# Layout of the pair weights in an edge-attention layer: two heads kept next to each other instead of in two separate halves

## The diff under test

The copy to `APART` no longer parts the two heads: it reads two neighbouring words of each 32-byte group and writes them next to each other. The two readers on VectorE take every second word of the result. Sizes, buffers, waits and the order of all instructions stay as they are.

```diff
-        APART = [x.rearrange("p (e n) -> p e n", e=2) for x in (EXPB[0:P, 0:2 * N], EXPB[0:P, 2 * N:4 * N], ATTRS[0:P, 0:2 * N])]
+        APART = [x.rearrange("p (n e) -> p n e", e=2) for x in (EXPB[0:P, 0:2 * N], EXPB[0:P, 2 * N:4 * N], ATTRS[0:P, 0:2 * N])]
...
-                        nc.scalar.copy(APART[j % 3], PAIRW[dt % 2][:, :, 2 * hp:2 * hp + 2].rearrange("p s e -> p e s")).then_inc(weights_apart, 1)
+                        nc.scalar.copy(APART[j % 3], PAIRW[dt % 2][:, :, 2 * hp:2 * hp + 2]).then_inc(weights_apart, 1)
...
-                            V.tensor_tensor_reduce(out=TS[i % NTS], in0=TS[i % NTS], in1=APART[(i // 2) % 3][:, i % 2, :], scale=1.0, scalar=0.0,
+                            V.tensor_tensor_reduce(out=TS[i % NTS], in0=TS[i % NTS], in1=APART[(i // 2) % 3][:, :, i % 2], scale=1.0, scalar=0.0,
...
-                                then(V.tensor_scalar(NEG[dt % 2] if dt else NEG0, APART[j % 3][:, 0, :], 0.0, MASK, ALU.is_equal, ALU.mult))
+                                then(V.tensor_scalar(NEG[dt % 2] if dt else NEG0, APART[j % 3][:, :, 0], 0.0, MASK, ALU.is_equal, ALU.mult))
```

## What the kernel has to compute

```python
qkv = (h @ Wqkv + bqkv).reshape(N, 3, H, DH)
q = qkv[:, 0] * D ** (-0.5)
k = qkv[:, 1]
v = qkv[:, 2]
logits = jnp.einsum('ehd,ehd->eh', q[src], k[dst])
a = logits + dist_attn + path_attn
mx = jax.ops.segment_max(a, dst, num_segments=N)
e = jnp.exp(a - mx[dst])
s = jax.ops.segment_sum(e, dst, num_segments=N)
sa = e / s[dst]
msg = v[src] * sa[:, :, None]
agg = jax.ops.segment_sum(msg, dst, num_segments=N).reshape(N, D)
```

## Baseline

| what | value |
|---|---|
| time, median of 3 runs | 1166.03 us (1165.9 to 1168.65) |
| the profiled execution's own time | 1168.53 us |
| its span, first to last instruction | 1166.7 us |
| mean granted TensorE clock | 0.971 of full |
| PE busy | 1048.1 us (90%) |
| DVE busy | 683.8 us (59%) |
| ACT busy | 566.6 us (49%) |
| POOL busy | 284.0 us (24%) |
| copies of pair weights (ACT L1277) in the chain that ended last | 2% on the page for EXPB buffers |

### Its profile

How to read it: one execution, slowest core, us unless ns; L and a number is a source line. 1 busy time by engine, 2 the same in 40 slices (tenths; PEclk the granted TensorE clock), 3 DMA queues, 4 the chain that set the end, 5 groups by cost and what they waited for, 6 DMA issues and landing times.

```text
span 1166.7 us, 15507 instructions
## 1 busy us (share of the span) xinstructions
PE 1048.1 (90%) x5833; PEld 764.3 (66%) x5833; DVE 683.8 (59%) x1286; ACT 566.6 (49%) x895; POOL 284.0 (24%) x237
## 2 busy tenths in 40 slices
PE   3899989799999999899999888879999888999894
PEld 2846557788877555589989666658998643444341
DVE  7755767866673568563445387758434662434344
ACT  2374544433344646263423599956332221766562
POOL 6103000045434555544410053320000050000004
PEclk9999999999999999999999989999999799999997
DMA  8996201133233121122227435132320775759935
GB/s 248 242 219 221 102 1 37 37 74 75 40 100 74 2 38 3 2 74 74 74 73 202 115 86 152 22 82 72 141 72 1 298 231 154 246 184 353 376 100 159
DMA packets 97480, 141.65 MB, mean 121 GB/s; under 512 B 47379, under 2 KB 47501, under 8 KB 96783
## 3 DMA queue, kind: packets, MB, share of 16 engines
q1 hardware_dynamic: 38798, 84.03, 21.1%
q0 software_dynamic: 49568, 40.52, 16.1%
q10 hardware_dynamic: 9042, 16.13, 4.4%
HBM read 111.57 MB, written 28.88 MB: 120 GB/s over the span
## 4 chain that ended last, share of the span: by engine, by line
PE 64%; DVE 13%; ACT 13%; issue 5%; DMA 2%; POOL 1%; SPq 1%; ACTq 1%; POOLq 0%; DVEq 0%
PE bank L487 18%; PE bank L758 14%; PE bank L476 5%; PE bank L858 5%; PE bank L555 4%; PE bank L579 3%; PE bank L561 2%; PE bank L872 2%; ACT EXPB L1277 2%; PE bank L785 2%; DMA EWS<-in_L_ffn_expert_w_dram 1%; PE bank L821 1%; ACT TRB L1290 1%; DVE st L1466 1%; DVE YLOW L1488 1%
## 5 line engine op out<-in xcount | busy, mean ns | idle before, releaser
L1038 POOL DMA_INDIRECT pair_table<-ATTRS,idx x80 | 172.4, 2155 | 299.8 <-DMA pair_table<-ATTRS,idx 186.6
L487 PE MATMUL bank<-YHIGH,WHIGH 128*128 128x314 f32 (+1 forms) x576 | 181.2, 315 | 13.0 <-DVE YLOW L1488 5.5
L487 PE MATMUL bank<-YLOW,WHIGH 128*128 128x314 f32 (+1 forms) x576 | 177.8, 309 | 0.0
L487 PE MATMUL bank<-YHIGH,WLOW 128*128 128x314 f32 (+1 forms) x576 | 177.7, 309 | 0.0
L487 PEld LDWEIGHTS bank<-YHIGH,WHIGH 128*128 128x128 f32 x576 | 110.4, 192 | 17.3 <-issue 11.0
L487 PEld LDWEIGHTS bank<-YLOW,WHIGH 128*128 128x128 f32 x576 | 110.3, 191 | 0.2
L487 PEld LDWEIGHTS bank<-YHIGH,WLOW 128*128 128x128 f32 x576 | 110.1, 191 | 0.0
L1314 ACT ACTIVATE ARENA<-bank,COLS 128x314 f32<-128x314 f32 (+1 forms) x96 | 49.7, 523 | 120.3 <-PE bank L487 120.3
L858 PE MATMUL bank<-EWS,ZB 128*64 x288 | 99.8, 490 | 2.1 <-ACT EW1B L1387 1.3
L758 PE MATMUL bank<-WHIGH,HTHIGH 128*125 128x512 f32 x240 | 96.0, 400 | 0.0
L758 PE MATMUL bank<-WLOW,HTHIGH 128*125 128x512 f32 x240 | 95.4, 397 | 0.0
(11 more groups left out here) (339 smaller groups left out, 2204.6 us busy)
## 6 DMA issues: line engine op xcount, KB each, us to landing
EWS<-in_L_ffn_expert_w_dram SPq DMA_DIRECT2D x16, 1536.0 KB, 13.2
W<-in_L_mix_W_dram SPq DMA_DIRECT2D x16, 1024.0 KB, 5.2
EWS<-in_L_ffn_expert_w_dram SPq DMA_DIRECT2D x16, 768.0 KB, 13.9
pair_table<-zero POOLq DMA_DIRECT2D x5, 2441.4 KB, 44.5
ARENA<-pair_table POOLq DMA_DIRECT2D x5, 2187.5 KB, 12.0
W<-in_L_gnn_W_dram SPq DMA_DIRECT2D x8, 1024.0 KB, 5.3
YT<-turn_rows ACTq DMA_DIRECT2D x34, 194.0 KB, 5.9
slot_in<-zero POOLq DMA_DIRECT2D x18, 256.0 KB, 6.8
```

Source lines behind the costliest of these rows:

```text
L487: ins = pe.matmul(b[:, 0:n], Wp[:, w, k, m * 128:(m + 1) * 128], X[:, k, n0:n0 + n], start=(k == 0 and i == 0), stop=(k == KD - 1 and i == 2))
L1038: pool.indirect_dma_start(out=pair_table[:, :], out_offset=bass.IndirectOffsetOnAxis(ap=idx[:, j:j + 1], axis=0), in_=VC[:, j, :], in_offs ...
```

## On the chip

The kernel now needs 0.79% less time.

The changed kernel takes 1157.65 us, the median of 5 runs (1155.23 to 1160.25), against 1166.03 before (5 runs, 1165.89 to 1168.65). The ratio is 0.9921, 95% interval 0.9899 to 0.9943: by it 9.2 us less, between 6.6 and 11.8 (the two medians lie 8.4 apart).

What follows compares the result with a forecast made beforehand. The prediction took ScalarE to bound the pair loop at 4.95 us a pair, then TensorE at 4.2 with losses. 16 x 0.75 = 12 us, less half a microsecond for the masks, gave 1154.5 us, between 1150 and 1161.

Steps and rivals of the forecast that it cites:

- ScalarE was the limit and the copy was its longest piece: Edge layer's pair loop: ScalarE busy all 25 us, 4.95 us a pair, of which the copy of weights takes 2.38.
- Why the old copy was slow: ScalarE's copy: reading one word every 32 bytes is slow; two neighbouring words would take about 1.25 us, saving 1.3.
- Every second word costs VectorE nothing: VectorE's readers of the copy: reading every second word should cost nothing; the weighing takes 814 ns for 625 words.
- The mask would lose 0.2 us by its reading: VectorE's mask, once a tile: it alone may lose 0.2 us from reading every second word.
- TensorE would limit next, at 4.0 and with losses 4.2 us a pair: Pair loop after the change: TensorE limits at 4.0 us a pair, taken as 4.2 with some loss between engines.
- ScalarE, forecast at 3.65 us a pair: Pair loop: the copy's saving of 1.3 us brings ScalarE's cycle to 3.65 us a pair.
- 3.7 us a pair, as forecast: Pair loop: VectorE's work put at 3.65 us a pair, below TensorE's 4.0.
- the masks were given half a microsecond in all: VectorE's masks at the tiles: half a microsecond taken off the 12 us gain.
- 0.62 us a pair gained and not 0.75: Pair loop: 0.75 us gained a pair over about 16 of the 20 pairs, 12 us.

## Looking back

### Why the prediction was right, and where a step of it was wrong

The forecast was 1154.5 us, range 1150 to 1161; measured were 1157.65 against 1166.03. Below, a pair is one of the 20 pairs of heads and tile that the edge layer works through, and the pair loop is the time from its first scores to the first split of its messages.

**ScalarE was the limit and the copy was its longest piece: right, and the main cause.** The gain is ScalarE's copy of the pair weights, 2.55 us before and 1.36 after, 20 times in a loop in which ScalarE had been busy for 25 of 25 us. With the new layout kept and only the copy put back to one head at a time (one word every 32 bytes read, every second word written), the copy took 2.55 us and the kernel 1170.66 us, against 1167.79 for the kernel before beside it. Against that kernel the changed one has 10.8 us less in the pair loop: 98.3 and 109.1 us.

**Why the old copy was slow: half right.** The forecast blamed the reading of one word every 32 bytes, and expected 1.25 us for two neighbouring words; it is 1.36 (1.09 ns a word, where a copy of neighbouring words has 0.95). But with two neighbouring words read and the two written 2500 bytes apart the copy takes 2.46 us and the kernel 1165.83. Either side jumping at every word costs 2.0 ns a word. The changed kernel gains because the layout lets both sides keep neighbours, so the readers on VectorE had to be changed with it. The Trainium skill, "SBUF — State Buffer", section "Door 1: The DMA port swizzle", says that SBUF has 16-byte lines and that at least two hits per line are needed for full rate. The traces agree: with at least two words per line on both sides the copy takes 1.36 us, with one on either side 2.46 to 2.55.

**Every second word costs VectorE nothing: right.** The weighing took 814 ns before and 817 after, and the mask of the first tile 479 ns with either layout.

**The mask would lose 0.2 us by its reading: wrong in size and in cause.** In tiles 1 to 4 it went from 0.49 to between 0.98 and 1.07 us. The changed kernel, timelines of GpSimd and VectorE (start us, us, what):

```profile
719.84 1.55 POOL L1057 TENSOR_SCALAR YT<-YT,rden 125x625 f32<-125x625 f32 x2 [1.18 <-DVE rden L1755]
...
720.67 1.06 DVE L1734 TENSOR_SCALAR TRB<-EXPB 125x625 f32<-125x625 f32 x1 [0.60 <-ACT EXPB L1277]
```

Before:

```profile
702.71 1.55 POOL L1057 TENSOR_SCALAR YT<-YT,rden 125x625 f32<-125x625 f32 x2 [1.46 <-DVE rden L1755]
...
704.77 0.49 DVE L1734 TENSOR_SCALAR TRB<-ATTRS 125x625 f32<-125x625 f32 x1 [1.83 <-ACT ATTRS L1277]
```

The changed kernel with a fifth of the messages left out, where the mask came first:

```profile
717.15 1.82 POOL L1057 TENSOR_SCALAR YT<-YT,rden 125x625 f32<-125x625 f32 x2 [1.12 <-DVE rden L1755]
...
717.83 0.49 DVE L1734 TENSOR_SCALAR TRB<-EXPB 125x625 f32<-125x625 f32 x1 [0.44 <-ACT EXPB L1277]
```

GpSimd's two scalings take 0.79 us each. In the changed kernel the mask starts 0.06 us after the second of them began, and ends 0.34 us after it. In the kernel before, the slow copy delayed the mask until GpSimd was done, at 704.26. In the third kernel, the mask came 0.10 us ahead of the second scaling; it kept its 0.49 us and the scaling took 1.04. Whichever starts second waits. The stride has no part in it: with the copy reading in pairs and writing apart, where the masks read neighbouring words, one of four still took 1.06 us, and with the new layout and the slow copy, where they read every second word, three of four took 0.49. The quicker copy moved the mask onto the scaling. The Trainium skill, "SBUF — State Buffer", section on SBUF's two separate sides, calls the port pair that VectorE and GpSimd share an exclusive lock for the whole instruction. The spans agree nearly: the one that comes second ends 0.34 us behind the scaling, or 0.65 us behind the mask, which is 0.14 to 0.15 us less than its own time alone (0.49, 0.79).

**TensorE would limit next, at 4.0 and with losses 4.2 us a pair: the step that failed, and why the gain is smaller.** TensorE does hold the pairs that have neither a mask nor a split of weights, but it needs less than the 4.0 us forecast: transposes, scores and messages in sequence take 3.8. Such pairs come at 3.77, 4.01 and 3.79 us, 3.86 in the mean, and not at 4.2. With the copy cut again, from 1.36 to 0.43 us, they stayed at 3.86; with 0.26 us less of messages on TensorE they got 0.07 us shorter, and then ScalarE was busy for all of them (11.36 of 11.36 us in three). So ScalarE, forecast at 3.65 us a pair, is less than 0.1 us behind TensorE.

What the forecast had too small is VectorE at the start of a tile. Its work between masks is 3.7 us a pair, as forecast (24.00 of 25 us with the mask computed once), but the masks were given half a microsecond in all (and 0.2 us for each of five tiles would have been 1.0). They cost 4.7: with the mask computed once the loop takes 93.6 us instead of 98.3, a pair 4.17 instead of 4.47 over 16 pairs, and the kernel 1152.5 us. That is 1.2 us for each of four tiles, by two things. The mask runs into GpSimd's scaling, and it waits up to 0.6 us for the copy of its tile. With the copy cut to a fifth that wait was gone and the loop 1.5 us shorter; with fewer messages two masks missed the scaling, and 1.6 of the 2.7 us that came off the loop came there.

Over the same 16 pairs the slow copy in the new layout takes 5.09 us a pair and the changed kernel 4.47: 0.62 us a pair gained and not 0.75. The forecast's two errors, 0.3 us a pair too much for TensorE (5 us in 16 pairs) and 4.2 us too little for the masks, nearly cancel. That the total came out 3 us from the forecast is in part luck.

**What stays open.** Between the traces of before and after the loop differs by 14.1 us (112.4 and 98.3), 3.3 more than the copy explains. Two falls of TensorE's granted clock stand there in the middle of the loop of the kernel before (to 0.56 and 0.55 over 3 us each, mostly the lower level of 1.2 GHz), in two pairs of 6.6 us that take 5.0 without them, 3.2 us together. They came again in a second trace of it, and in neither of two kernels with a copy of 2.5 us and nearly the same waits (0.5 and 1.0 us). Whether the kernel before always has them isn't known. The totals speak rather against it: had it always 3.3 us more in the loop than the kernel with the slow copy in the new layout, that one would be quicker by as much, and it took between 0.7 us less and 5.6 us more. And the gain of the change, 6.6 to 11.8 us, holds the 9.2 that are left of the copy's 10.8 after the 1.6 us lost behind the loop, but not the 12.5 that would be left of 14.1. Neither settles it, as the start of the loop moves by more than this from trace to trace.

### What to carry to other kernels

A copy that parts interleaved data doesn't have to finish the parting: if two neighbours are read together and written together, and the next engine reads every second word at no cost, the copy loses nearly half its time (2.55 to 1.36 us). Check both sides of the copy, because here jumps in the writes cost about as much as jumps in the reads. When the limiting engine gets quicker, price the one behind it with everything that it does once a tile too, and look for operations of VectorE and GpSimd that the old slowness had kept apart.

### What the runs showed of the hardware that was not expected

- ScalarE's copy of 1250 words: 2.55 us with reads 32 bytes apart and neighbouring writes, 2.46 with paired reads and writes 2500 bytes apart, 2.55 with reads 32 bytes apart and writes of every second word, 1.36 with paired reads and neighbouring writes. Writes of every second word add nothing to the slow reads.
- VectorE's one-input mask and GpSimd's scaling hold each other up, in either order: the mask's 0.49 becomes 0.94 to 1.07 us, the scaling's 0.79 becomes 1.00 to 1.07. VectorE's split of a weight (two inputs) does the same to the scaling: 0.79 becomes 2.82 us.
- After the same two waits of TensorE, 0.5 and 1.0 us, the granted clock fell to 0.56 over 3 us in one kernel and stayed at 1.00 in another. The fall cost the pair 1.6 us.
- The loop begins between 659.7 and 672.7 us in eight traces, and the first of the key comparisons (L1549) 451.4 to 452.3 us ahead of it in each. In the late ones the chain leads back to GpSimd's zeroing of the slots (L1027), which began at 98.6 us in the earliest and at 113.5 in the latest. So a spread of up to 13 us arises in the first fifth of the kernel, which the change doesn't touch; that it comes from there was read, not tried.
